# Two layers of routed low-rank adapters: the gated ranks are turned by VectorE in 32x32 squares and carried to their partitions through DRAM instead of being transposed on TensorE

## What was changed

The eight transposes on TensorE go. `turn_hg` has VectorE turn each 32x32 square of the gated ranks in place; the blocks then lie on wrong partitions. SyncE stores them to a DRAM buffer (256 KB for each half), and four loads of 64 KB (two issued by SyncE, two by ScalarE, in pieces of 512 bytes) bring them back on the rank partitions as `hgT_raw`. ScalarE and VectorE make `hgT_hi` and `hgT_lo` from that tile in SBUF. TensorE now computes `wide(0)` and `wide(1)` ahead of `low_gates(0)`; the orders of ScalarE and VectorE change as shown.

```diff
@@ -71,6 +74,11 @@
         cd = sb("cd", [ER, 2, RP], F32R)
         hgT_hi, hgT_lo = sb("hgT_hi", [ER, CH, N], F32R), sb("hgT_lo", [ER, CH, N], F32R)
+        hg_by_square = nc.dram_tensor("hg_by_square", [CH, P, ER // SQ, P], F32, kind="Internal").ap()
+        hg_sq = sb("hg_sq", [P, CH, ER // SQ, TPC, SQ])
+        hgT_raw = sb("hgT_raw", [ER, CH, P // SQ, TPC, SQ])
         lowT = sb("lowT", [3 * R1, CH, N], F32R)
         b1_stack = sb("b1_stack", [3 * R1, D], F32R)
         aw_raw = sb("aw_raw", [P, K, AW])
@@ -168,7 +176,9 @@
         logits_ok, top_val_ok, top_idx_ok, gap_ok = sem("logits_ok"), sem("top_val_ok"), sem("top_idx_ok"), sem("gap_ok")
         exp_ok, denom_ok, inv_ok, top_w_ok = sem("exp_ok"), sem("denom_ok"), sem("inv_ok"), sem("top_w_ok")
         gate_hot_ok, hot_w_ok, gates_ok, hg_ok = sem("gate_hot_ok"), sem("hot_w_ok"), sem("gates_ok"), sem("hg_ok")
-        hgT_done, hgT_hi_ok, hgT_lo_ok = sem("hgT_done"), sem("hgT_hi_ok"), sem("hgT_lo_ok")
+        hg_sq_ok, hgT_hi_ok, hgT_lo_ok = sem("hg_sq_ok"), sem("hgT_hi_ok"), sem("hgT_lo_ok")
+        hg_out = [sem(f"hg_out{c}") for c in range(CH)]
+        hgT_in = [sem(f"hgT_in{c}") for c in range(CH)]
         low_done, low_x_ok, low_g_ok, low_ok = sem("low_done"), sem("low_x_ok"), sem("low_g_ok"), sem("low_ok")
         lowT_ok, lowT_hi_ok, lowT_lo_ok = sem("lowT_ok"), sem("lowT_hi_ok"), sem("lowT_lo_ok")
@@ -183,6 +193,18 @@
         def blk(j):
             return slice(j * P, (j + 1) * P)
+        def by_rank(c, b):
+            return (hgT_raw[b * SQ:(b + 1) * SQ, c, :, :, :].rearrange("r q j t -> r q (j t)"),
+                    hg_by_square[c, :, b, :].rearrange("(q r) n -> r q n", r=SQ))
+        def by_token(t):
+            return t.rearrange("r q j t -> r j q t")
+        def in_order(t):
+            return t.rearrange("r (j q t) -> r j q t", j=TPC, t=SQ)
         BLOCKS = [(c, o, toks(c), bank[o]) for c in range(CH) for o in range(K)]
@@ -214,6 +236,13 @@
                     sp.dma_start(aw_raw[:, :, :], aw).then_inc(aw_in, 16)
                     sp.dma_start(ids_sb[:, :, :], ids).then_inc(ids_in, 16)
             sp.dma_start(b1_raw[:, :], b1).then_inc(b1_in, 16)
+            for c in range(CH):
+                sp.wait_ge(hg_sq_ok, c + 1)
+                sp.dma_start(hg_by_square[c], hg_sq[:, c, :, :, :].rearrange("p b j t -> p b (j t)")).then_inc(hg_out[c], 16)
+                sp.wait_ge(hg_out[c], 16)
+                for b in range(0, ER // SQ, 2):
+                    sp.dma_start(*by_rank(c, b)).then_inc(hgT_in[c], 16)
             for n, (c, o, s, b) in enumerate(BLOCKS):
                 sp.wait_ge(out_ok[n], 1)
@@ -286,9 +315,14 @@
                 act.wait_ge(gap_ok, c + 1)
                 act.activation(top_exp[:, c * TPC:(c + 1) * TPC, 1], gap[:, c * TPC:(c + 1) * TPC], ACT.Exp).then_inc(exp_ok, 1)
+            def fetch(c):
+                act.wait_ge(hg_out[c], 16)
+                for b in range(1, ER // SQ, 2):
+                    act.dma_start(*by_rank(c, b)).then_inc(hgT_in[c], 16)
             def hgT_half(c):
-                act.wait_ge(hgT_done, c + 1)
-                hi(hgT_hi[:, c, :], bank[4 + c], hgT_hi_ok)
+                act.wait_ge(hgT_in[c], 16 * (ER // SQ))
+                hi(in_order(hgT_hi[:, c, :]), by_token(hgT_raw[:, c, :, :, :]), hgT_hi_ok)
             def lowT_half(c):
                 act.wait_ge(lowT_ok, (c + 1) * P // R1)
@@ -305,12 +339,14 @@
             gate_exp(0)
             for t in tiles(1):
                 h_out(t)
+            fetch(0)
+            gate_exp(1)
             hgT_half(0)
-            gate_exp(1)
             act.wait_ge(b1_in, 16)
             hi(b1_stack[:, :], b1_raw[:, :], b1_hi_ok)
+            fetch(1)
+            hgT_half(1)
             lowT_half(0)
-            hgT_half(1)
             for n in range(0, K, 2):
                 out_copy(n)
             lowT_half(1)
@@ -421,9 +457,14 @@
                                   hb[:, s, hg_cols].rearrange("p j (e r) -> p j e r", e=E),
                                   gates[:, s, :].unsqueeze(3).to_broadcast([P, TPC, E, R0]), ALU.mult).then_inc(hg_ok, 1)
+            def turn_hg(c):
+                dve.wait_ge(hg_ok, c + 1)
+                dve.transpose(hg_sq[:, c, :, :, :].rearrange("p b j t -> p j b t"),
+                              hb[:, c * TPC:(c + 1) * TPC, hg_cols].rearrange("p j (b r) -> p j b r", r=SQ)).then_inc(hg_sq_ok, 1)
             def hgT_half(c):
                 dve.wait_ge(hgT_hi_ok, c + 1)
-                lo(hgT_lo[:, c, :], bank[4 + c], hgT_hi[:, c, :], hgT_lo_ok)
+                lo(in_order(hgT_lo[:, c, :]), by_token(hgT_raw[:, c, :, :, :]), in_order(hgT_hi[:, c, :]), hgT_lo_ok)
             def pick_x(c):
                 s = slice(c * TPC, (c + 1) * TPC)
@@ -463,10 +504,12 @@
             top_two(0)
             gate(0)
+            turn_hg(0)
             pick_x(0)
-            hgT_half(0)
             top_two(1)
             gate(1)
+            hgT_half(0)
+            turn_hg(1)
             pick_x(1)
             dve.wait_ge(b1_hi_ok, 1)
             lo(b1_stack[R1:2 * R1, :], b1_raw[R1:2 * R1, :], b1_stack[R1:2 * R1, :], b1_lo_ok)
@@ -511,12 +554,6 @@
                     mm(h_bank(t)[:, 0:NW], x_hi[:, k, s], mn_lo[:, k, narrow_cols])
                     last = mm(h_bank(t)[:, 0:NW], x_lo[:, k, s], mn_hi[:, k, narrow_cols], stop=(k == K - 1))
                 last.then_inc(h_done, 1)
-
-            def transpose_hg(c):
-                pe.wait_ge(hg_ok, c + 1)
-                for i, t in enumerate(tiles(c)):
-                    last = nc.tensor.transpose(bank[4 + c][:, blk(i)], hb[:, t, hg_cols], ident[:, :])
-                last.then_inc(hgT_done, 1)
             def low_gates(c):
                 pe.wait_ge(hgT_hi_ok, c + 1)
@@ -622,21 +659,16 @@
             for t in range(TILES):
                 narrow(t)
-            pe.wait_ge(ident_set, 2)
+            wide(0)
+            wide(1)
             pe.wait_ge(cd_hi_ok, 2)
             pe.wait_ge(cd_lo_ok, 2)
-            transpose_hg(0)
-            wide(0)
             pe.wait_ge(hb_ok, TILES)
             low_gates(0)
             experts_out(0)
-            wide(1)
             experts_out(1)
             wide(2)
             experts_out(2)
-
-            pe.wait_ge(low_g_ok, TPC)
-            transpose_hg(1)
             wide(3)
             experts_out(3)
             pe.wait_ge(b1_hi_ok, 1)
@@ -645,6 +677,8 @@
             pe.wait_ge(lowT_lo_ok, 1)
             for n in range(K):
                 labelers_out(n)
+            pe.wait_ge(low_g_ok, TPC)
             low_gates(1)
             pe.wait_ge(out_ok[0], 1)
             wide(K)
```

More of the change, by code:

```diff
@@ L49, in build @@
     HALF = N // 2
+    SQ = 32
     WARMUPS, SHORT_WARMUPS = 7, 2
```

## What the kernel has to compute

```python
# layer 0: 8 experts of rank 16, the two best by logit + language bias are mixed
base = x @ W.T
logits = x @ Wr.T + 5.0 * one_hot(language_ids)
gates = two-hot of softmax(top_2(logits))            # per token, 8 values
h = einsum('btd,erd->bter', x, A)                    # per token, 8 x 16 = 128 ranks
x = x + base + 2.0 * einsum('bter,bte,eor->bto', h, gates, B)
# layer 1: 5 labelers of rank 32, one chosen per sequence
low = einsum('bsi,bir->bsr', x, lora_A[labeler_index])
x = x + x @ W1.T + 0.5 * (low @ lora_B_w.T)
```

## Baseline

| what | value |
|---|---|
| time, median of 3 runs | 73.02 us (72.91 to 73.14) |
| time of the profiled execution / its span | 73.79 us / 72.0 us |
| TensorE busy | 68.2 us, 95% of the span, 393 matmuls |
| VectorE busy | 42.8 us, 59% |
| ScalarE busy | 27.3 us, 38% |
| chain that ended last | PE 68%, DMA 16%, DVE 8%, ACT 2% |
| granted TensorE clock | full in all 40 slices |
| ScalarE write of one `hgT_hi` half, 128x512 | 0.60 us |

### Its profile

One profiled execution on the slowest core, in us unless ns is written; L12 is line 12 of the kernel. 1 busy time (PEld: TensorE's weight loads), 2 busy tenths in 40 slices (PEclk: granted clock), 3 DMA queues, 4 the chain that ended last, 5 costly groups with the idle time before them and its releaser, 6 DMA issues.

```text
span 72.0 us, 1057 instructions
## 1 busy us (share of the span) xinstructions
PE 68.2 (95%) x393; PEld 60.9 (85%) x393; DVE 42.8 (59%) x114; ACT 27.3 (38%) x66; POOL 0.8 (1%) x8
## 2 busy tenths in 40 slices
PE   5999999999979999999999999999999999999950
PEld 2379999999779999999998988888888888889940
DVE  0086582799999960079406999995549995103200
ACT  5362780899996222243332400006450006006020
POOL 4000000000000000000000000000000000000000
PEclk9999999999999999999999999999999999999999
DMA  0989699999100000000000000000007800000942
GB/s 5 299 296 347 197 338 311 357 366 376 43 1 0 0 0 0 0 0 18 0 0 0 0 0 0 0 0 0 0 0 270 310 13 0 0 0 0 362 148 73
DMA packets 3717, 7.43 MB, mean 103 GB/s; under 512 B 544, under 2 KB 800, under 8 KB 3712
## 3 DMA queue, kind: packets, MB, share of 16 engines
q1 hardware_dynamic: 3712, 7.37, 29.3%
HBM read 5.27 MB, written 2.10 MB: 102 GB/s over the span
## 4 chain that ended last, share of the span: by engine, by line
PE 68%; DMA 16%; DVE 8%; ACT 2%; issue 1%; SPq 1%
PE ps L486 67%; DMA lr_raw<-in_lr 16%; DVE x_lo L323 3%; DVE mn_lo L323 2%; PE ps L518 1%; ACT r_hi L236 1%; DVE l_lo L323 1%; DVE b_lo L323 1%; DVE lr_raw L329 1%; SPq L201 1%; ACT xy L301 1%; SPq L200 1%; DVE r_lo L323 0%
## 5 line engine op out<-in xcount | busy, mean ns | idle before, releaser
L486 PE MATMUL ps<-x_hi,mn_hi 128*128 128x512 f32 (+1 forms) x36 | 13.4, 372 | 0.0
L486 PE MATMUL ps<-x_hi,mn_lo 128*128 128x512 f32 (+1 forms) x36 | 13.2, 366 | 0.0
L486 PE MATMUL ps<-x_lo,mn_hi 128*128 128x512 f32 (+1 forms) x36 | 13.2, 365 | 0.0
L486 PE MATMUL ps<-mn_lo,x_hi 128*128 128x296 f32 x32 | 9.5, 298 | 0.0
L486 PE MATMUL ps<-mn_hi,x_lo 128*128 128x296 f32 x32 | 9.5, 298 | 0.0
L486 PE MATMUL ps<-mn_hi,x_hi 128*128 128x296 f32 x32 | 9.5, 298 | 0.0
L236 ACT ACTIVATE lowT<-lowT_raw 32x512 fp32r<-32x512 f32 x4 | 2.5, 631 | 14.9 <-DVE lowT_raw L453 14.8
L486 PE MATMUL ps<-r_hi,l_hi 128*128 128x288 f32 (+1 forms) x32 | 7.8, 337 | 0.0
L486 PEld LDWEIGHTS ps<-x_hi,mn_lo 128*128 128x128 f32 x36 | 6.8, 188 | 1.1
L486 PEld LDWEIGHTS ps<-x_lo,mn_hi 128*128 128x128 f32 x36 | 6.8, 189 | 1.0
L486 PEld LDWEIGHTS ps<-x_hi,mn_hi 128*128 128x128 f32 x36 | 6.8, 188 | 1.0
(11 more groups left out here) (75 smaller groups left out, 108.2 us busy)
## 6 DMA issues: line engine op xcount, KB each, us to landing
xy<-in_x SPq DMA_DIRECT2D x8, 256.0 KB, 5.6
out<-xy SPq DMA_DIRECT2D x7, 256.0 KB, 2.3
lr_raw<-in_lr SPq DMA_DIRECT2D x3, 592.0 KB, 5.3
lr_raw<-in_lr0r SPq DMA_DIRECT2D x1, 320.0 KB, 3.2
lr_raw<-in_lr0f SPq DMA_DIRECT2D x1, 272.0 KB, 2.7
aw_raw<-in_aw SPq DMA_DIRECT2D x1, 272.0 KB, 5.7
b_raw<-in_b SPq DMA_DIRECT2D x1, 256.0 KB, 6.1
out<-xy SPq DMA_DIRECT2D x2, 128.0 KB, 1.7
```

Of the source, the lines that this page charges most:

```text
L486: return nc.tensor.matmul(to, stationary, moving, start=start, stop=stop)
```

## Expected

TensorE was taken to bound the kernel, its chain unbroken from 20.2 to 69.5 us. With the round trip hidden, 73.02 - 0.88 = 72.14 us; predicted 72.2 us, 8 times in 10 between 71.9 and 73.3.

## Timing with the edit

Change in run time: -0.93%.

The changed kernel took 72.46 us (median of 6, 72.16 to 72.65) where the kernel before took 72.98 us (median of 6). The two medians lie 0.52 us apart; the measured ratio is 0.9907, 95% interval 0.9882 to 0.9932, which is 0.68 us less (0.50 to 0.86). The prediction was 72.2 us, range 71.9 to 73.3.

What follows compares the result with a forecast made beforehand.

Steps and rivals of the forecast that it cites:

- eight transposes: On TensorE's chain: removing them saves 0.44 us for each half, 0.88 us in all, if no wait replaces them.
- the slack: Before low_gates(0): first half's low part complete at 41.5 us, TensorE reaches it at 42.3, some 0.8 us spare.
- The turn on VectorE: First half's gated ranks: 1.3 us allowed, from 0.32 us for 32x128 elements, ending at 35.6 us.
- the last load's landing: Four loads back from DRAM, first half: 2.3 us allowed, second issue included, landing at 40.2 us.
- The store: 256 KB to DRAM, first half: lands in 2.3 us with the queues empty, at 37.9 us.
- the round trip: First half's new path through DRAM: hidden, since it must fit behind the two wide blocks.
- two wide blocks, 24 matmuls: TensorE reaches low_gates(0) 24 matmuls after 37.2 us, at 0.21 us each, so at 42.3 us.
- over 4 us to spare: Second half's ranks: over 4 us beyond their round trip of about 5 us.
- The labelers' chain: lowT complete at 50.7 us, labelers_out asks near 51.7: moves little, up to 1 us of delay free.
- The feared case: 512-byte loads land in 5.6 us, TensorE idles 2.5 us before low_gates(0), 74.6 us; slower overall had chance 0.18.

## Review

### Why the prediction was right

**The main cause: eight transposes left TensorE.** The kernel was predicted to lose the 0.44 us that the chain charges for the four transposes of each half, 0.88 us in all. In the seven traces where TensorE doesn't wait for the new path, the time from the end of `narrow` to the last output copy was 32.50 us in the three with transposes on TensorE and 31.61 us in the four without them: 0.89 us. With the transposes put back into the changed kernel, their result unread and the path through DRAM kept, the time was 73.12 us beside 73.18 us for the kernel before. With TensorE's new order alone it was 73.11 us. Neither the order nor the new path gains; TensorE's freed time does, because from the end of `narrow` to the last copy TensorE never waits and everything taken from it comes off the end.

**No wait replaced them; the slack was near what was said, partly by luck.** The prediction had the first half's low part complete at 41.5 us and TensorE asking at 42.3 us, 0.8 us to spare. The trace has 40.8 and 41.9 us, 1.1 us to spare. From the gated ranks to the low part complete it summed 7.2 us, and the trace has 7.1 us (33.68 to 40.79), but two terms were off by some 0.6 us each and cancelled. The turn on VectorE took 0.71 us where 1.3 was allowed. From the store's landing to the last load's landing it took 2.9 us (36.5 to 39.4) where 2.3 was allowed, second issue included; a single load landed 1.8 to 2.6 us after its issue. The store took 2.0 us where 2.3 was taken from the median of the output stores, but these don't run with the queues empty, as the prediction had it: the first four were issued within 1.8 us. The turn was overpriced because the price for 32x128 elements, 0.32 us, was multiplied by four; for four times the elements per partition (and all 128 partitions) VectorE took 2.2 times as long. The Trainium skill, page "DMA: Bandwidth & Descriptors", section "Anatomy of one DMA — SWDGE (gpsimd) path", gives a fit of 2.0 us fixed plus bytes/436 GB/s for DMAs issued by GpSimd, an estimate of 2.6 us for 256 KB. The store here was issued by SyncE, another path, and took 2.0 us.

**What hides the round trip is work in front, not speed.** With `low_gates(0)` put straight behind `wide(0)`, TensorE asked at 39.14 us and got the ranks at 40.94 us; the kernel took 74.47 us, 1.8% more than before the change. The prediction counted two wide blocks, 24 matmuls, and that was the step on which its sign hung.

**What it did not see: VectorE's order set the arrival as much as the DMA did.** It summed turn, store, load, high part and low part. In the trace the high part was complete at 40.07 us and VectorE, busy with the second half's gates until about 40.1 us, took up the low part at 40.10 us. The prediction's sum had no term for that work; here it ended together with the high part and cost nothing. For the second half the prediction spoke of over 4 us to spare. The ranks' high part was complete at 46.49 + 0.63 = 47.1 us and TensorE asked at 52.04 us, but VectorE's list held the low part back behind the labelers' one until 49.87 us, so 1.5 us were left. Nothing waited, so the time didn't suffer.

**The labelers' chain.** It was said that it moves little and has up to 1 us free. `lowT` was complete at 49.16 + 0.68 = 49.8 us and asked for at 51.11 us: 1.3 us free.

**The feared case did not happen.** Loads in 512-byte pieces as late as the loads of x, 5.6 us, would have meant 74.6 us. They landed in 1.8 to 2.6 us. While the weights and x are loaded, the DMA engines are busy for 6 to 9 tenths of each slice; these loads ran with nothing else under way, in slices at 3 and 5 tenths. That this is why they land sooner is likely, but no run put other traffic beside them.

**Why 72.46 and not 72.2.** In the first measurement the gain was 0.68 us by the ratio (0.50 to 0.86) and 0.52 us by the medians, short of 0.88. ScalarE's DMA queue was suspected; with all loads issued by SyncE the kernel took 72.24 us beside 72.11 us for the changed kernel on the same chip, so no cost of that queue shows. There the changed kernel was 1.19 us faster than the kernel before by the medians (ratio 0.9827, 0.9774 to 0.9881). The part that the change touches is 0.89 us shorter in every trace; the part in front of it, which waits on the loads of weights, ended anywhere from 36.10 to 37.14 us. This spread of single executions, 1.04 us, is larger than the 0.2 to 0.4 us by which the measured gains miss 0.88. That it is what moved them is likely and not shown, nor is it shown that the front takes the same time on average before and after.

### What to carry to other kernels

When the chain that ends last runs through one engine alone from the changed place to the end, work moved off it comes off the time at its full price in the chain, even onto a path of 5 us, if the engine's own list has work that doesn't need the result. Find that work first, count it in matmuls, and compare with the whole of the new path, including the in-order list of the engine that does its last step. Measure such a gain over the stretch that the change touches when the loads in front spread by more than the gain: here 0.89 us came out of every pair of traces, and the medians of whole executions gave 0.52 and 1.19 us.

### What the runs showed of the hardware

- A turn of 32x32 squares on VectorE over 128x512 fp32 took 0.71 us, as long as an elementwise operation of that size (0.69 us); one over 32x128 took 0.32 us. Such short ones are dear for what they move.
- Four 128x128 transposes of fp32 on TensorE cost 0.44 us of the chain, 0.11 us each, though the profile gives a single one 0.27 us: they overlap in the pipeline.
- ScalarE read `hgT_raw` in another order of elements (`by_token`, runs of 32) in 0.63 us, against 0.60 us from a PSUM bank in order; VectorE took 0.69 us for either.
- Store to DRAM, wait, load back: 5.0 us for 256 KB with idle DMA engines, from the end of the turn to the start of the read. Four loads all issued by SyncE landed 0.4 us later than two issued by SyncE and two by ScalarE (ScalarE's read of them began at 39.86 instead of 39.44 us). The Trainium skill, page "DMA: Bandwidth & Descriptors", section "Issuing engines are not separate DMA queues", says that issuing from several engines saves only the time of issuing. The traces agree: an issue took 0.3 to 0.45 us, the single issuer needed 1.77 us for four where two issuers needed about 0.8 us each for two, and the 0.4 us lost are less than that difference.
